# Layer-norm reciprocal roots: power operation on GpSimd instead of guess and Newton steps, and new step lists, in a fused cross-attention and feed-forward kernel

**Profiler page.** One profiled execution on the slowest core, in us unless ns is written; L12 is line 12 of the kernel. 1 busy time (PEld: TensorE's weight loads), 2 busy tenths in 40 slices (PEclk: granted clock), 3 DMA queues, 4 the chain that ended last, 5 costly groups with the idle time before them and its releaser, 6 DMA issues.

```text
span 282.3 us, 5170 instructions
## 1 busy us (share of the span) xinstructions
PE 214.7 (76%) x1562; PEld 123.7 (44%) x1562; DVE 216.0 (77%) x558; ACT 149.3 (53%) x317; POOL 117.7 (42%) x309
## 2 busy tenths in 40 slices
PE   0375797898899899799979997999688747658505
PEld 0252564655655454375427643764253331313203
DVE  2387855957927747899699899968996899999871
ACT  0230183291494697549655956696569727362300
POOL 5340695062462460267417731462067057241130
PEclk9996599999999999969986999799959985655757
DMA  6891001002001001000500220021015013060514
GB/s 175 288 344 63 2 2 56 5 1 58 3 7 50 6 0 57 1 3 0 114 19 5 38 39 0 23 55 22 5 47 103 2 31 82 0 113 2 111 37 130
DMA packets 27796, 14.83 MB, mean 53 GB/s; under 512 B 20344, under 2 KB 27000, under 8 KB 27769
## 3 DMA queue, kind: packets, MB, share of 16 engines
q1 hardware_dynamic: 27769, 14.50, 20.0%
HBM read 8.06 MB, written 2.10 MB: 36 GB/s over the span
## 4 chain that ended last, share of the span: by engine, by line
PE 38%; DVE 19%; issue 16%; ACT 13%; DMA 7%; POOL 3%; SPq 2%; ACTq 0%; POOLq 0%; DVEq 0%
DVE negm L870 7%; ACT pT L521 7%; PE pa L635 6%; PE ps_sc L667 4%; PE ps_sc L694 4%; DMA q2T<-q2h 3%; DVE hh L945 3%; PE pb L731 3%; PE pg L768 3%; DMA wraw<-in_w1T 3%; PE ps_sc L661 2%; ACT kz L508 2%; PE pb L645 2%; PE pa L708 2%; PE pg L752 2%
## 5 line engine op out<-in xcount | busy, mean ns | idle before, releaser
L870 DVE TENSOR_REDUCE negm<-ps_sc 128x4 f32<-128x480 f32 x64 | 38.3, 650 | 18.4 <-PE ps_sc L667 18.2
L521 ACT ACTIVATE pT<-ps_sc,mask_col 120x512 f32<-120x512 f32 x64 | 39.0, 707 | 4.5 <-PE ps_sc L694 4.5
L752 PE MATMUL pg<-w1q,q1b 128*128 128x512 bf16 x64 | 23.4, 454 | 13.8 <-ACT u L562 8.8
L768 PE MATMUL pg<-w2q,q2T 128*128 128x256 f16 x128 | 23.0, 341 | 12.9 <-DMA q2T<-q2h 10.5
L431 POOL TENSOR_SCALAR m_part<-negm 128x16 bf16<-128x16 f32 x16 | 3.3, 205 | 61.3 <-DVE negm L870 61.3
L465 POOL TENSOR_SCALAR q2h<-hh,sc 128x1024 f16<-128x1024 f32 x16 | 18.0, 1122 | 25.6 <-DVE deq L976 20.7
L405 POOL TENSOR_TENSOR tmp<-rs 128x2 f32<-128x2 f32 x48 | 13.2, 276 | 29.0 <-DVE rs L838 26.3
L562 ACT ACTIVATE u<-pg,deq 128x512 f32<-128x512 f32 x32 | 21.7, 680 | 6.8 <-PE pg L753 6.0
L768 PEld LDWEIGHTS pg<-w2q,q2T 128*128 128x128 f16 x128 | 14.5, 120 | 21.8 <-issue 17.6
L635 PE MATMUL pa<-xnT,wq 128*128 128x256 f32 x64 | 21.2, 491 | 2.5 <-ACT xnT L491 2.5
L569 ACT ACTIVATE junk<-u,negmu 128x1024 bf16<-128x1024 f32 x16 | 18.2, 1138 | 9.1 <-DVE negmu L938 9.1
(11 more groups left out here) (112 smaller groups left out, 464.7 us busy)
## 6 DMA issues: line engine op xcount, KB each, us to landing
x_raw<-in_x SPq DMA_DIRECT2D x8, 256.0 KB, 2.7
out<-y SPq DMA_DIRECT2D x16, 128.0 KB, 2.1
wraw<-in_w1T SPq DMA_DIRECT2D x1, 1024.0 KB, 8.2
wraw<-in_w2T SPq DMA_DIRECT2D x1, 1024.0 KB, 9.1
cT<-in_ctxT SPq DMA_DIRECT2D x8, 120.0 KB, 2.7
wkv<-in_Wkv SPq DMA_DIRECT2D x1, 512.0 KB, 4.6
g_row<-in_g SPq DMA_DIRECT2D x1, 512.0 KB, 6.5
b2n_row<-in_b2n SPq DMA_DIRECT2D x1, 512.0 KB, 7.6
```

Of the source, the lines that this page charges most:

```text
L521: nc.scalar.activation(pT[:, 2 * g:2 * g + 2, :].rearrange("s h t -> s (h t)"), sc[g % ROWS][0:S, :], ACT.Exp, bias=mask_col[:, b:b + 1]). ...
L752: nc.tensor.matmul(pg[c][:, :], q1b[:, t, k, :], w1q[:, k, cols], start=(k == 0), stop=False)
L768: nc.tensor.matmul(pg[t][:, 0:D], q2T[:, t, k, :], w2q[:, k, :], start=(k == 0), stop=False)
L870: nc.vector.tensor_reduce(negm[:, t, j * CH:(j + 1) * CH], sc[j][:, 0:CH * S].rearrange("p (h s) -> p h s", h=CH), X, ALU.max, negate=True ...
```

**Old kernel.**

- time, median of 2 runs: 282.55 us (282.32 to 282.78)
- profiled execution, own time: 284.12 us
- profiled execution, span: 282.3 us
- mean granted TensorE clock: 0.861 of full speed
- TensorE matmul (PE) busy: 214.7 us, 76%
- VectorE (DVE) busy: 216.0 us, 77%, 558 instructions
- ScalarE (ACT) busy: 149.3 us, 53%
- GpSimd (POOL) busy: 117.7 us, 42%, 309 instructions
- chain of waits that ended last: PE 38%, DVE 19%, issue 16%, ACT 13%, DMA 7%, POOL 3%

**Computes.**

```python
def layernorm(x, g, b):
    mu = jnp.mean(x, axis=-1, keepdims=True)
    var = jnp.mean((x - mu) ** 2, axis=-1, keepdims=True)
    return (x - mu) * jax.lax.rsqrt(var + 1e-5) * g + b

# attention: _layernorm has no gain or bias
q = (_layernorm(x) @ Wq + bq); k, v = split(context @ Wkv + bkv)
attn = softmax(where(mask, q k^T / sqrt(16), -max))
x = x + (attn v) @ Wp + bp
# feed-forward; bitlinear rounds x to 127 steps per token, w to -1, 0, 1 with one scale
h = layernorm(_layernorm(x), ln1_g, ln1_b)
h = gelu(bitlinear(h, w1, b1))
h = layernorm(h, ln2_g, ln2_b)
x = x + bitlinear(h, w2, b2)
```

**Modification.** The variance, its epsilon and the root move to GpSimd for all three norms: one multiply-add, and one tensor-tensor power with a tile of -0.5 as exponent. The guess and the Newton steps are gone. The third root is a stage of GpSimd now. Since the tiles have other writers, some waits are new. Every step list of the five engines has a new order, and with it the batch index of many stages in a step; there is one step less.

```diff
...
@@ -266,17 +265,15 @@
 
         row = lambda r: r[:, :].rearrange("p (o d) -> p o d", o=1).to_broadcast([P, NT, D])
 
-        NEWTON = 3
-        STATS = 2 * NT + 3
-        POOL_ROOT = 4 * NEWTON
-        DVE_ROOT = 3 + 3 * NEWTON
+        STATS = 2 * NT
+        ROOT = 2
         SCALE_PARTS = 4
         BIASES = 3
         SCALE1 = 5
         HIDDEN = 5
-        CONSTANTS_BUILT = 10
-        MASKS_BUILT = 12
-        STEPS = range(B + 8)
+        CONSTANTS_BUILT = 11
+        MASKS_BUILT = 13
+        STEPS = range(B + 7)
 
         block = ctx.enter_context(nc.Block())
 
...
@@ -371,6 +368,7 @@
             build(nc.gpsimd.tensor_scalar(ident_bf[:, :], ident[:, :], 1.0, 0.0, ALU.mult, ALU.add))
             build(nc.gpsimd.tensor_scalar(ident_h[:, :], ident[:, :], 1.0, 0.0, ALU.mult, ALU.add))
             build(nc.gpsimd.memset(ones[:, :], 1.0))
+            build(nc.gpsimd.memset(minus_half[:, :], -0.5))
             build(nc.gpsimd.memset(ones_bf[:, :], 1.0))
             build(nc.gpsimd.memset(ones_h[:, :], 1.0))
             build(nc.gpsimd.memset(shift_share[:, :], -SHIFT / P))
@@ -398,19 +396,17 @@
                 part(4, nc.gpsimd.tensor_tensor(b1_f[:, 0, :], b1_f[:, 1, :], b1_part[:, 1, :], ALU.subtract))
                 part(5, nc.gpsimd.tensor_scalar(b1_part[:, 2, :], b1_f[:, 0, :], 1.0, 0.0, ALU.mult, ALU.add))
 
-            def newton(b, s, v, r, tmp):
-
-                c = Chain(pool, s, POOL_ROOT, b)
-                for _ in range(NEWTON):
-                    c.step(nc.gpsimd.tensor_tensor(tmp[:, :], r[:, :], r[:, :], ALU.mult))
-                    c.step(nc.gpsimd.tensor_tensor(tmp[:, :], tmp[:, :], v[:, :], ALU.mult))
-                    c.step(nc.gpsimd.tensor_scalar(tmp[:, :], tmp[:, :], -0.5, 1.5, ALU.mult, ALU.add))
-                    c.step(nc.gpsimd.tensor_tensor(r[:, :], r[:, :], tmp[:, :], ALU.mult))
+            def root(b, s, raw, v, r, mul, add):
+
+                c = Chain(pool, s, ROOT, b)
+                c.step(nc.gpsimd.tensor_scalar(v[:, :], raw, mul, add, ALU.mult, ALU.add))
+                c.count(nc.gpsimd.tensor_tensor(r[:, :], v[:, :], minus_half[:, :], ALU.pow))
                 c.end()
 
             def input_root(b):
                 pool.wait_ge(s_stat1, STATS * (b + 1))
-                newton(b, s_rs1, var1, rs1, tmp1)
+                wait(pool, s_xn, b)
+                root(b, s_rs1, mv1[:, :, 1], var1, rs1, 1.0, LN_EPS)
 
             def residual_input(b):
 
@@ -434,7 +430,15 @@
 
             def x1_root(b):
                 pool.wait_ge(s_stat2, STATS * (b + 1))
-                newton(b, s_rs2, var2, rs2, tmp2)
+                wait(pool, s_h1, b)
+                root(b, s_rs2, mv2[:, :, 1], var2, rs2, 1.0 + LN_EPS, LN_EPS * LN_EPS)
+
+            def hidden_root(b):
+                for s in s_usq:
+                    pool.wait_ge(s, b + 1)
+                for s in s_hh:
+                    wait(pool, s, HIDDEN * (b - 1) + 1)
+                root(b, s_rs3, usq[:, :], var3, rs3, 1.0 / HID, LN_EPS)
 
             def scale_parts(b):
 
@@ -466,18 +470,19 @@
                                         ).then_inc(s_q2h[t], 1)
 
             def step(i):
-                at(i - 5, scale_parts)
+                at(i - 4, x1_root)
                 at(i - 7, quantise_hidden, 1)
-                at(i - 7, quantise_hidden, 0)
-                if i == 3:
-                    b1_parts()
-                at(i - 4, x1_root)
-                at(i - 2, residual_input)
-                at(i - 2, maximum_parts, 0)
+                at(i - 6, hidden_root)
                 if i == 1:
                     masks()
                 at(i - 5, second_bias)
+                at(i - 2, maximum_parts, 0)
+                at(i - 2, residual_input)
                 at(i - 2, maximum_parts, 1)
+                at(i - 6, quantise_hidden, 0)
+                at(i - 4, scale_parts)
+                if i == 2:
+                    b1_parts()
                 at(i, input_root)
 
             for i in STEPS:
...
@@ -776,36 +781,36 @@
                 nc.tensor.matmul(pb[:, 0:2], ones[:, :], wsum[:, :], start=True, stop=True).then_inc(s_wtot, 1)
 
             def step(i):
-                at(i - 2, transposes_out, 1)
+                at(i - 5, first_product, 1, 1)
+                at(i - 3, transposes_out, 1)
+                at(i - 1, queries)
+                at(i - 3, project, 1)
+                if i == 4:
+                    second_weight_sums()
+                at(i - 2, key_scores, 0)
+                at(i - 7, second_product, 0)
+                if i == 2:
+                    weight_totals()
+                at(i - 1, keys_values)
+                at(i - 7, second_product, 1)
+                at(i - 2, key_scores, 1)
+                at(i - 2, values, 0)
+                at(i - 4, transposes_first, 0)
+                at(i - 2, values, 1)
+                at(i - 1, token_scores, 0)
+                at(i - 2, values, 2)
+                at(i - 2, values, 3)
+                at(i - 4, transposes_first, 1)
+                at(i - 4, first_product, 0, 1)
+                at(i - 2, transposes_values, 0)
+                at(i - 1, token_scores, 1)
+                at(i - 2, transposes_out, 0)
+                at(i - 4, first_product, 0, 0)
                 at(i, transposes_x)
-                if i == 1:
-                    weight_totals()
-                at(i - 2, project, 1)
-                at(i, queries)
-                if i == 3:
-                    second_weight_sums()
-                at(i - 1, key_scores, 0)
-                at(i - 6, second_product, 1)
-                at(i, keys_values)
-                at(i - 1, key_scores, 1)
-                at(i - 1, values, 0)
-                at(i - 6, second_product, 0)
-                at(i - 1, values, 1)
-                at(i - 3, transposes_first, 0)
-                at(i, token_scores, 0)
-                at(i - 1, values, 2)
-                at(i - 3, transposes_first, 1)
-                at(i - 1, values, 3)
-                at(i - 3, first_product, 0, 1)
-                at(i - 1, transposes_values, 0)
-                at(i, token_scores, 1)
-                at(i - 1, transposes_out, 0)
-                at(i - 3, first_product, 0, 0)
-                at(i - 1, project, 0)
-                at(i - 1, transposes_values, 1)
-                at(i - 3, first_product, 1, 0)
-                at(i, transposes_max)
-                at(i - 3, first_product, 1, 1)
+                at(i - 2, project, 0)
+                at(i - 2, transposes_values, 1)
+                at(i - 1, transposes_max)
+                at(i - 4, first_product, 1, 0)
 
             pe.wait_ge(s_const, CONSTANTS_BUILT)
             pe.wait_ge(s_wproj, 16 * 4)
...
@@ -822,29 +827,15 @@
                 for t in range(NT):
                     wait(dve, s, STATS * b + t + 1)
                     c.count(nc.vector.bn_aggr(mv[:, t, :], st[:, t, :]))
-                c.done()
-                c.step(nc.vector.tensor_scalar(v[:, :], mv[:, :, 1], mul, add, ALU.mult, ALU.add))
-                for k in range(2):
-                    if k:
-                        c.done()
-                    c.count(guess(k, v, r, tmp))
                 c.end()
-
-            def guess(k, v, r, tmp):
-
-                if k == 0:
-                    return nc.vector.tensor_scalar(tmp[:, :].bitcast(I32), v[:, :].bitcast(I32), 1, None,
-                                                   ALU.logical_shift_right)
-                return nc.vector.tensor_scalar(r[:, :].bitcast(I32), tmp[:, :].bitcast(I32), -1.0, RSQRT_MAGIC,
-                                               ALU.mult, ALU.add)
 
             def input_statistics(b):
                 dve.wait_ge(s_x[b % 2], 16 * (b // 2 + 1))
-                wait(dve, s_rs1, POOL_ROOT * b)
-                statistics(b, x_raw[b % 2], st1, mv1, var1, rs1, tmp1, s_stat1, 1.0, LN_EPS)
+                wait(dve, s_rs1, ROOT * b)
+                statistics(b, x_raw[b % 2], st1, mv1, s_stat1)
 
             def normalise(b):
-                dve.wait_ge(s_rs1, POOL_ROOT * (b + 1))
+                dve.wait_ge(s_rs1, ROOT * (b + 1))
                 wait(dve, s_xnT_ps, b)
                 for t in range(NT):
                     last = nc.vector.tensor_scalar(xn[:, t, :], x_raw[b % 2][:, t, :], mv1[:, t, 0:1], rs1[:, t:t + 1],
@@ -894,8 +885,8 @@
             def x1_statistics(b):
                 for t in two:
                     dve.wait_ge(s_x1[t], b + 1)
-                wait(dve, s_rs2, POOL_ROOT * b)
-                statistics(b, x1[b % 2], st2, mv2, var2, rs2, tmp2, s_stat2, 1.0 + LN_EPS, LN_EPS * LN_EPS)
+                wait(dve, s_rs2, ROOT * b)
+                statistics(b, x1[b % 2], st2, mv2, s_stat2)
 
             def centre(b):
 
...
@@ -945,21 +936,8 @@
                 nc.vector.scalar_tensor_tensor(hh[:, t, :], u[:, t, :], negmu[:, t:t + 1], g2_row[:, :],
```

(128 more changed lines are left out.)

**Forecast.** A loop of handovers, with VectorE and TensorE close to full, was taken to bound the kernel. Full steps 11.5, drain 5.5 and fill 3 us made 20 us, so 262.5 us, shaded to 263.5 us, range 252 to 275 us.

**After the run.** Run time went down by 8.4%.

The changed kernel takes 261.72 us as the median of 11 runs (256.6 to 266.42). Against the kernel before, 281.88 us in 10 runs, the ratio is 0.9162 (95% interval 0.9102 to 0.9222): 8.4% faster. The profiled execution took 260.0 us, with a span of 258.1 us against 282.3 us.

A forecast was written before the change was run, and what follows sets the result against it.

The forecast's parts named there:

- The sum of 20 us: Whole kernel: 11.5 us in full steps, 5.5 us in the drain and 3 us in the fill, giving 262.5 us.
- the fill: Start of the kernel: first root shorter by about 2 us, weights' sums no longer ahead of the first maxima; 3 us.
- each full step: Full batch steps: 3.6 us leaves VectorE, TensorE's order and waits become the limit, so 2.3 us is gained per step.
- the drain's three batches: End of the kernel: three batches pass VectorE in turn, root in the chain, each saving about 1.8 us; 5.5 us.
- the microsecond taken off for the new lists: Whole kernel: leaning slightly to less gain from the new order of lists moved the forecast from 262.5 to 263.5 us.
- That no engine alone bounds a step: Full steps: a loop of handovers sets the 27.5 and 27.2 us, with VectorE and TensorE close to full.
- Five full steps: Middle of the kernel: five full steps were counted as gaining 2.3 us each, 11.5 us together.
- The price of the power operation: GpSimd's roots: priced by a 266 ns product of two 128x2 tiles; a two-instruction root takes about 0.6 us with handover.
- one more microsecond: GpSimd's roots: were a root 1 us dearer, GpSimd would still be far from full, at 14.32 us of 27.5.
- some us on top, lean to less gain: All engines' step lists: the new order may win or lose some us beyond the 20 us, slightly likelier less gain.
- The rival: GpSimd's list: third root waits there, TensorE waits 1 to 1.5 us longer over eight steps; 292 us; slower chance 0.05.

**Why the prediction was right, and where its sum was not.**

The prediction was 263.5 us (252 to 275 us), faster. Measured were 261.7 us against 281.9 us, ratio 0.9162, which is 23.6 us of 281.9. Direction and range came out, and so did the mechanism. The sum of 20 us was some 4 us short: the fill and each full step gained more than was put down for them, the drain's three batches gained less but a fourth root belongs to it, and the microsecond taken off for the new lists had the wrong sign.

**The main cause is the 26 us of small dependent instructions that left VectorE.** With only the roots changed, and every list left as it was but for the third root's move to GpSimd, the kernel took 266.2 us (ratio 0.9501, 4 runs): 14 us by the ratio for 22.3 us of VectorE's work. With everything changed but the third root, which stayed on VectorE with its twelve instructions of 2.43 us in all, it took 283.6 us (ratio 1.0082). The profile puts 19.8 us of that loss where third roots run, for 18.5 us of work; the other 3.7 us lie in the fill, ahead of the first third root, where TensorE's granted clock was 0.67 instead of 0.81 for one step, for a reason that stays open. Where the root stands late in VectorE's list does not matter: four kernels with the root moved behind the last maximum, or also behind the first residual, in old and in new lists, stayed within 0.3% of the kernel before (ratios 0.9979 and 0.9977 in the old lists, 0.9999 and 1.0004 in the new ones, each with 1 in its interval). In the new lists that is up to 0.8% less than with the root in its first place, against the 9% that the root costs there. The root on GpSimd is also shorter, 1.31 instead of 2.43 us from the variance to the normalise. That 1.1 us is less than the 2.6 and 2.4 us that the root on VectorE added to a step, so the shorter root by itself does not account for them; how the two share the gain was not tried.

**That no engine alone bounds a step: right, and the conclusion drawn from it too timid.** The prediction granted a full step 2.3 of the 3.6 us taken from VectorE, as TensorE with 24.7 us of work would become the limit. VectorE's busy time in two full steps fell by 2.9 us each (23.8 to 20.9, 24.6 to 21.8 us) and the steps by 3.3 and 2.4 us. TensorE's 24.7 us were no floor: in the first of these steps its busy time was 24.7 us at a granted clock of 0.87, 22.4 us at 0.93 and 20.7 us at 1.00 (the last in the run with the sums of the weights moved). In the second it fell from 24.7 to 23.3 us at the same 0.93, which the clock does not explain. TensorE is in the loop all the same, as the prediction said: at the full clock, with VectorE's work unchanged, the steps of the new lists took 22.6 and 23.1 us instead of 24.2 and 24.8. VectorE's idle time was 3.7 and 2.6 us a step before, 3.3 and 3.1 us after, 3.1 and 2.6 us with the third root put back, and 1.5 us at the full clock in that run. So it does not take up work added to VectorE, but it shrinks when TensorE is faster.

**Five full steps: the wrong count, made up by their size.** In the kernel before the first third root starts at 115.0 us, and from TensorE's transposes of the maxima of batch 3 to those of batch 7 there are four such steps. Together they went from 107.2 to 95.0 us, 12.2 us or 3.05 us each, where 11.5 us had been put down for five of 2.3 us. With only the roots changed they took 95.9 us.

**The fill: 3 us predicted, 5.5 us measured ahead of batch 3.** Cut at the transposes of the maxima of batch 3, it went from 94.0 to 88.5 us. This is the term that was mis-sized most. With the shorter first root the normalise of batch 0 starts 2.9 us earlier, at 5.8 instead of 8.6 us (predicted 2 us), but only 1.6 us of that reach TensorE, which now waits for a DMA transfer until 7.9 us. The sums of the weights are worth at most 1.8 us, by putting them back. With only the roots changed the gain is 1.4 us, so 4.1 us belong to the new lists together with the new roots. What the prediction missed there is TensorE's list: the transposes of x for the next batch now stand ahead of the transposes of the maxima, and start at 23.9 instead of 29.9 us. With only the roots changed they start at 29.0 us, 8.0 us after that x was ready.

**The drain: 5.5 us predicted for three batches, 4.1 us measured for them.** From the start of the third root of batch 5 (at 236.9 us before, 216.8 us after) to the end it took 45.4 us before and 41.3 us after; with only the roots changed 42.4 us. Behind the last transposes of the maxima lie four third roots, not three, and that stretch went from 81.1 to 74.6 us, 6.5 us (6.3 us with only the roots changed). A root saves 1.1 us in its chain there, not the 1.8 us put down, as the power operation is dearer than assumed. Cut at the last transposes of x the difference is 5.3 us, close to the 5.5 by luck: the new lists leave more work behind that cut (471 matmuls instead of 454).

**The price of the power operation: 0.27 us guessed from a product of the same shape, 0.8 us measured** (shortest 0.69 us). In the last batch a third root takes 1.3 us from the variance to the normalise instead of the 0.6 us put down. As the prediction said of one more microsecond, GpSimd had room for it: it is busy 11.9 us of a 24.2 us step.

**The new lists: "some us on top, lean to less gain".** They are worth about 3.4% of the old time with the new roots (0.9501 to 0.9162) and cost 4.5% with the old ones (295.4 us, ratio 1.0451, 4 runs). The rival, in which the third root waits in GpSimd's list and the kernel takes 292 us, did not happen: VectorE waited 2.6 us in all for third roots from GpSimd. The 295.4 us are near its number, but the third root stood on VectorE there, so they are no case of it. With the new roots the lists gain in the fill as told, and in a full step 1.2 us (22.6 us with them, 23.8 us without, at the same full clock). Why the new lists are so poor with the old roots is open. The third root is the larger part of it: with that root on VectorE and the other two in their new form the new lists take 283.6 us (ratio 1.0082), so the other two are the rest, about 3.7%. TensorE's wait for the first residual, 11.5 us in all in that kernel, is not the reason as far as the other runs tell: taken away with the third root on VectorE, it left the time where it was.

**What to carry to other kernels.**

In a pipeline where two engines are each 86 to 91% busy in a step, do not take idle time of 3 us a step as slack: work taken off one of them came back at 0.6 to 1.1 of its size (14 us for 22.3, 23.6 us for 26.1, 19.8 us for 18.5), and moving the same work within the end of its list brought nothing. A chain of tiny dependent instructions is worth more as two slow instructions on an engine with room than as twelve fast ones on one without. Test a new order together with the operations it was made for: the same lists gained 3.4% with one set and lost 4.5% with the other. And when the order changes, cut the timeline at an event with the same work behind it in both kernels; at another one, gain seems to move from one stretch to the next.

**What the runs showed of the hardware.**

Quantisation on GpSimd, one input and one output in SBUF, took 1118 to 1124 ns in the kernel before and in the kernel with only the roots changed, and a median of 2078 ns in the changed kernel. In the old list VectorE runs a maximum with one input beside it, in the new list a scalar-tensor-tensor with two full inputs. The timelines of VectorE and GpSimd, first of the kernel before, then of the changed one:

```profile
259.45 1.21 DVE L972 TENSOR_REDUCE amax<-hh 128x1 f32<-128x1024 f32 x1
259.63 1.12 POOL L465 TENSOR_SCALAR q2h<-hh,sc 128x1024 f16<-128x1024 f32 x1 [8.83 <-DVE deq L976]
```

```profile
245.84 1.27 DVE L942 SCALAR_TENSOR_TENSOR hh<-hh,rs,b2n_row 128x1024 f32<-128x1024 f32 x1
246.02 2.08 POOL L469 TENSOR_SCALAR q2h<-hh,sc 128x1024 f16<-128x1024 f32 x1 [3.17 <-DVE deq L954]
```

The quantisation of the second fence starts 0.18 us after the VectorE instruction, which ends at 247.11 us, and ends at 248.10 us: 1.0 us after it, about what it takes alone. It also goes the other way, and it reaches the roots (changed kernel):

```profile
216.46 1.28 DVE L936 SCALAR_TENSOR_TENSOR hh<-u,negmu,g_row 128x1024 f32<-128x1024 f32 x1
216.78 1.01 POOL L402 TENSOR_SCALAR var<-usq 128x2 f32<-128x2 f32 x1 [0.94 <-issue]
217.87 0.69 POOL L403 TENSOR_TENSOR rs<-var,minus_half 128x2 f32<-128x2 f32 x1
218.53 1.26 POOL L462 TENSOR_TENSOR x1b<-x,b_row 128x512 f32<-128x512 f32 x1
218.60 2.27 DVE L942 SCALAR_TENSOR_TENSOR hh<-hh,rs,b2n_row 128x1024 f32<-128x1024 f32 x1 [0.86 <-POOL rs L403]
```

The variance for two values lasts 1.01 us and ends at 217.79 us, just behind the VectorE instruction; the normalise, 1.28 us otherwise, lasts 2.27 us beside an addition on GpSimd that ends at 219.79 us. The Trainium skill, "SBUF — State Buffer", section "SBUF: two separate sides", says that VectorE with two SBUF inputs and GpSimd share a pair of ports under an exclusive lock, held for the whole instruction, where the GpSimd instruction reads SBUF. By that rule the quantisation of the second fence waits for the normalise, in the third the variance waits for VectorE and the normalise for GpSimd, and the maximum with its one input blocks nobody. The trace agrees: 2.08 us is the 1.12 us of before plus the better part of its neighbour's remaining 1.1 us. What this waiting costs the changed kernel as a whole was not tried.
